# Own rows of the edge targets computed per window in the edge stage, in place of a table of three bf16 parts

## The edit

The projection makes the source half only; its addition of the bias moves from ScalarE's copy and the target half to one pass of VectorE, and `wtab` is no longer written there (the general path makes it for itself, as float32). The transposed normalised nodes are kept whole in the space of `keep`, feature by feature, with the nodes in their natural order (tile t holds nodes 125 t to 125 t + 124). In the edge stage ScalarE takes, for each window, the 32 columns of each of four strips out of it; TensorE multiplies them with the target weights into `p_win`, ahead of that window's sums; ScalarE copies the result to `win` as float32; and one float32 matmul per strip spreads it, with a float32 `hotT`, in place of three bf16 matmuls. As `keep` is taken, the product with `Wr` goes from `use_kv` to a table in DRAM, `hktab`, and the node stage loads it tile by tile. The routing counts positions in the new order of the nodes.

```diff
@@ -62,7 +62,8 @@
 
         tabs = Tables()
         tabs.gather = dram("gtab", [TROWS, GW])
-        tabs.window = dram("wtab", [TROWS, 3, 2 * D], BF16)
+        tabs.window = dram("wtab", [TROWS, 2 * D])
+        tabs.node = dram("hktab", [N, D])
         tabs.halves = dram("halves", [HR, 4 * 64], I16)
         tabs.key = dram("key", [RG * 128 * 128], U16)
...
-        early = keep[:, :, :].rearrange("p t d -> p (t d)")
+        early = turned(keep)
...
+        xT = early.rearrange("p (k n) -> p k n", k=2)
@@ -260,34 +251,24 @@
...
-            for s in range(TT + 2):
-                if s < TT:
-                    sp.wait_ge(s_gc, s + 1)
-                    for r in SPLIT:
-                        sp.dma_start(rows_g[r, s:s + 1, :], gs[r, s % 2:s % 2 + 1, :]).then_inc(s_stg[s % 2], 16)
-                t = s - 2
-                if t >= 0:
-                    sp.wait_ge(s_lo, t + 1)
-                    for r in SPLIT:
-                        sp.dma_start(rows_w[r, t:t + 1, :],
-                                     ws[r, t % 4:t % 4 + 1, :, :].rearrange("p s k d -> p s (k d)")
-                                     ).then_inc(s_stw[t % 4], 16)
-            for b in range(2):
-                sp.wait_ge(s_stg[b], 32 * (TT // 2))
+            for s in range(TT):
+                sp.wait_ge(s_gc, s + 1)
+                for r in SPLIT:
+                    sp.dma_start(rows_g[r, s:s + 1, :], gs[r, s % 4:s % 4 + 1, :]).then_inc(s_stg[s % 4], 16)
             for b in range(4):
-                sp.wait_ge(s_stw[b], 32 * ((TT - b + 3) // 4))
+                sp.wait_ge(s_stg[b], 32 * ((TT - b + 3) // 4))
 
@@ -323,28 +304,17 @@
             pool.wait_ge(s_prep, 4)
...
-            h = 0
-            for t in range(TT):
-                if t == FREE:
-                    pool.wait_ge(s_rowd, 16 * 5)
-                    pool.wait_ge(s_recd, 16 * 3)
-                pool.wait_ge(s_xT, t + 1)
-                pool.tensor_copy(keep[:, t:t + 1, 0:2 * P],
-                                 xT[:, t % 2, :, :].rearrange("p k n -> p (k n)").unsqueeze(1)).then_inc(s_kept, 1)
-                if t == GATHER0:
-                    pool.wait_ge(s_hist, 4)
-                    pool.wait_ge(s_recd, 16 * 3)
-                for _i in range(2):
-                    if t >= GATHER0 and h < NH:
-                        neighbours(h)
-                        h += 1
+            pool.wait_ge(s_hist, 4)
+            pool.wait_ge(s_recd, 16 * 3)
+            for h in range(NH):
+                if h % 2 == 0:
+                    pool.wait_ge(s_xT, GATHER0 + h // 2 + 1)
+                neighbours(h)
 
         @block.scalar
         def _(act):
             act.wait_ge(s_dv, 2)
             for r in (N, N + 75):
-                act.dma_start(tabs.window[r:r + 75, :, :].rearrange("r k d -> r (k d)"),
-                              zero[0:75, :].bitcast(BF16)).then_inc(s_zst, 16)
                 act.dma_start(tabs.gather[r:r + 75, 0:2 * D], zero[0:75, 0:2 * D]).then_inc(s_zst, 16)
@@ -376,35 +346,22 @@
                         act.wait_ge(s_norm, t - 1)
                     nc.scalar.activation(rstd[0:P, t % 2:t % 2 + 1], mv[0:P, t % 2, 1:2], ACT.Sqrt, bias=eps[0:P, :]
                                          ).then_inc(s_std, 1)
-                if 0 <= s < TT:
-                    act.wait_ge(s_mg, s + 1)
-                    if s >= 2:
-                        act.wait_ge(s_stg[s % 2], 32 * (s // 2))
-                    nc.scalar.copy(gs[0:P, s % 2, :], p_g[0:P, s % 2, :]).then_inc(s_gc, 1)
                 t = s + 2
                 if 0 <= t < TT:
                     act.wait_ge(s_T, t + 1)
-                    if t >= 2:
-                        act.wait_ge(s_mw, t - 1)
-                        act.wait_ge(s_kept, t - 1)
-                    nc.scalar.copy(xT[:, t % 2, :, :].rearrange("p k n -> p (k n)"), p_T[:, 0:2 * P]).then_inc(s_xT, 1)
-                if 0 <= s < TT:
-                    act.wait_ge(s_full, s + 1)
-                    if s >= 4:
-                        act.wait_ge(s_stw[s % 4], 32 * (s // 4))
-                    nc.scalar.copy(ws[0:P, s % 4, 0, :], wf[0:P, s % 2, :]).then_inc(s_hi, 1)
-                t = s - 1
-                if t >= 0:
-                    act.wait_ge(s_r1, t + 1)
@@ -503,25 +460,11 @@
                     if t >= 2:
                         dve.wait_ge(s_norm, t - 1)
                     V.bn_aggr(mv[0:P, t % 2, :], stats[0:P, t % 2, :]).then_inc(s_stats, 1)
-                t = s - 1
-                if 0 <= t < TT:
-                    dve.wait_ge(s_hi, t + 1)
-                    if t >= 2:
-                        dve.wait_ge(s_mid, t - 1)
-                        dve.wait_ge(s_lo, t - 1)
-                    V.tensor_tensor(r1[0:P, t % 2, :], wf[0:P, t % 2, :], ws[0:P, t % 4, 0, :], ALU.subtract
-                                    ).then_inc(s_r1, 1)
-                t = s - 2
-                if 0 <= t < TT:
-                    dve.wait_ge(s_mid, t + 1)
-                    V.tensor_tensor(ws[0:P, t % 4, 2, :], r1[0:P, t % 2, :], ws[0:P, t % 4, 1, :], ALU.subtract
-                                    ).then_inc(s_lo, 1)
                 if 0 <= s < TT:
-                    dve.wait_ge(s_mw, s + 1)
-                    if s >= 2:
-                        dve.wait_ge(s_hi, s - 1)
-                        dve.wait_ge(s_r1, s - 1)
-                    V.tensor_tensor(wf[0:P, s % 2, :], p_w[0:P, s % 2, :], bias4[0:P, 0, :], ALU.add).then_inc(s_full, 1)
+                    dve.wait_ge(s_mg, s + 1)
+                    if s >= 4:
+                        dve.wait_ge(s_stg[s % 4], 32 * (s // 4))
+                    V.tensor_tensor(gs[0:P, s % 4, :], p_g[0:P, s % 4, :], bias4[0:P, 0, :], ALU.add).then_inc(s_gc, 1)
@@ -561,13 +504,12 @@
             for s in range(-2, TT):
                 if s >= 0:
                     pe.wait_ge(s_xT, s + 1)
-                    for pt, c, done, free in ((p_g, 0, s_mg, s_gc), (p_w, 2, s_mw, s_full)):
-                        if s >= 2:
-                            pe.wait_ge(free, s - 1)
-                        for k in range(2):
-                            last = nc.tensor.matmul(pt[0:P, s % 2, :], xT[:, s % 2, k, :], w[:, k, c * D:(c + 2) * D],
-                                                    start=(k == 0), stop=(k == 1))
-                        last.then_inc(done, 1)
+                    if s >= 4:
+                        pe.wait_ge(s_gc, s - 3)
+                    for k in range(2):
+                        last = nc.tensor.matmul(p_g[0:P, s % 4, :], xT[:, k, s * P:(s + 1) * P], w[:, k, :],
+                                                start=(k == 0), stop=(k == 1))
+                    last.then_inc(s_mg, 1)
                 t = s + 2
                 if t < TT:
...
         hot = sb(st, "edge_hot", [128, 2, NS, WQ, W])
-        hotT = sb(st, "hotT", [128, 2, WQ * 128], BF16)
+        hotT = sb(st, "hotT", [128, 2, WQ * 128])
         rows = sb(st, "rows", [128, WQ * 128], BF16)
-        win = sb(st, "win", [128, 2, 3, 2 * D], BF16)
+        win = sb(st, "win", [128, 2, 2 * D])
         wres = sb(st, "wres", [128, 2, 2 * D])
...
         flag = sb(st, "flag", [1, 4])
+        hkst = sb(st, "hkst", [128, 2, D])
+        xnT = turned(keep)
+        xn_t = xnT.rearrange("p (k n) -> p k n", k=2)
+        xn_w = xnT[:, 0:2 * (TT * D // 2)].rearrange("p (k n) -> p k n", k=2)
+        own = sb(st, "own", [128, NS, 2, W])
+        rows_k = tabs.node.rearrange("(t p) d -> p t d", p=P)
         p_bc = ps(st, "p_bc", [128, NS, 512])
         p_win = ps(st, "p_win", [128, 2, 512])
@@ -712,13 +663,6 @@
                 return sp.value_load(ix.base_i[0:1, bass.ds(i + s * NWS, 1)], min_val=0, max_val=N)
 
             def load(i, b):
-                firsts = [base(s, i) for s in range(NS)]
-                if past(i, 2):
-                    sp.wait_ge(s_exp, 8 * i - 8)
-                    sp.sem_inc(s_turn)
-                for s in range(NS):
-                    sp.dma_start(win[s * W:(s + 1) * W, b, :, :], tabs.window[bass.ds(firsts[s], W), :, :]
-                                 ).then_inc(s_win[b], 16)
                 if past(i, 1):
                     sp.wait_ge(s_hotT, i)
                     sp.sem_inc(s_turn)
@@ -765,12 +709,28 @@
                         load(i + 1, 1 - b)
                     if not isinstance(i, int) or i <= PLAIN:
                         store(i - 1, 1 - b, j - 1 + b)
+            def node_rows(j, b, w):
+                sp.wait_ge(s_free, 2 * w + 3 - TT)
+                sp.sem_inc(s_turn)
+                for r in SPLIT:
+                    sp.dma_start(rows_k[r, bass.ds(w - TT, 1), :], hkst[r, b:b + 1, :]).then_inc(s_hk[b], 16)
             turn(0, 1)
-            with sp.Fori(1, PLAIN // 2) as j:
+            with sp.Fori(1, TT // 2) as j:
                 turn(j, 0)
                 turn(j, 1)
+            turn(TT // 2, 0)
+            turn(TT // 2, 1)
+            node_rows(TT // 2, 0, TT)
```

(163 more changed lines are left out.)

66 lines of the change are left out of this document (30 added, 36 removed).

## The computation

```python
xn = _layernorm(x)
def _coo_sum(rows, cols, msg_in, msg_out):
    msg_vect = relu(msg_in[rows] + msg_out[cols])
    return zeros_like(msg_out).at[rows].add(msg_vect)
msgs_1 = _coo_sum(src, dst, xn @ W1_1 + b1_1, xn @ W2_1 + b2_1)
msgs_2 = _coo_sum(dst, src, xn @ W1_2 + b1_2, xn @ W2_2 + b2_2)
h_2 = concat([msgs_1, msgs_2]) @ Wo + bo
h_1 = xn @ Wr + br
x = x + relu(h_1 + h_2) + attention(xn)     # attention: k, v and kv over all nodes, then q @ kv @ wo
x = x + experts(_layernorm(x))              # 8 experts, capacity 977
```

## Where the time went without the edit

| what | value |
|---|---|
| time, median of 3 executions | 3,049.43 us (3,046.52 to 3,049.58) |
| the profiled execution: its own time, its span | 3,053.34 us, 3,051.6 us |
| busy, share of the span: TensorE, VectorE, ScalarE, GpSimd | 70%, 68%, 42%, 60% |
| moved by DMA | 679.43 MB, 223 GB/s |
| window loads from `wtab` | 404 of 96.0 KB |
| gathers from `gtab` | 1,616 |

### Its profile

The page is one execution under the profiler, slowest core; times in us unless marked ns, Lnnn a source line. Parts: engine busy times, 40 slices in busy tenths (PEclk is TensorE's granted clock), DMA queues, the critical chain, the costliest instruction groups (busy, mean ns, idle before and its releaser), DMA issues. The chain is left out here.

```text
span 3051.6 us, 50981 instructions
## 1 busy us (share of the span) xinstructions
PE 2145.4 (70%) x12724; PEld 877.1 (29%) x12724; DVE 2069.6 (68%) x4105; ACT 1296.9 (42%) x1771; POOL 1827.6 (60%) x1971
## 2 busy tenths in 40 slices
PE   2994666666666666576666666666655984999997
PEld 1441111111111111111111111111112873676675
DVE  4785888888888777778777787767663664222222
ACT  1652544544445544444444444444442330333333
POOL 2532777777777777777777777777773431223222
PEclk7997888888888888888877787888896996999999
DMA  7666898898988889988898898988985662123320
GB/s 179 196 186 201 273 277 274 274 275 275 277 275 273 276 273 277 274 266 273 276 277 273 274 275 275 278 271 276 275 270 185 207 190 55 58 65 112 81 57 1
DMA packets 274920, 679.43 MB, mean 223 GB/s; under 512 B 75337, under 2 KB 112396, under 8 KB 274475
## 3 DMA queue, kind: packets, MB, share of 16 engines
q0 software_dynamic: 139360, 500.09, 53.8%
q1 hardware_dynamic: 116698, 172.88, 19.0%
q10 hardware_dynamic: 18792, 5.64, 0.8%
HBM read 592.97 MB, written 91.44 MB: 224 GB/s over the span
## 5 line engine op out<-in xcount | busy, mean ns | idle before, releaser
L786 POOL DMA_INDIRECT gb<-gtab,gidx x1616 | 1532.4, 948 | 529.4 <-issue 465.8
L1031 ACT ACTIVATE gb<-gb 128x1024 f32<-128x1024 f32 x808 | 853.9, 1057 | 1083.0 <-DVE gb L861 1044.0
L861 DVE TENSOR_TENSOR gb<-gb,p_bc 128x1024 f32<-128x1024 f32 x808 | 949.5, 1216 | 319.4 <-DMA gb<-gtab,gidx 294.3
L1097 PE MATMUL p_bc<-win,hotT 32*128 32x512 bf16 x4848 | 401.2, 441 | 643.3 <-DVE gb L861 617.1
L1111 PE MATMUL p_win<-gb,edge_hot 128*32 128x512 f32 x3232 | 555.5, 767 | 68.6 <-ACT gb L1031 64.7
L1097 PEld LDWEIGHTS p_bc<-win,hotT 32*128 32x128 bf16 x4848 | 96.9, 99 | 1057.5 <-DVE gb L861 946.3
L870 DVE SCALAR_TENSOR_TENSOR equal<-gb,p_op 128x512 bf16<-128x512 int16 x404 | 273.6, 677 | 0.0
L1785 POOL DMA_INDIRECT out<-y,slot_out x64 | 66.0, 1031 | 345.1 <-DVE y L1872 328.9
L1915 PE MATMUL p_y<-w,hT 128*128 128x256 f32 x1024 | 222.4, 379 | 0.7 <-ACT hT L1803 0.7
L1903 PE MATMUL p_hid<-tokT,w 128*128 128x512 f32 (+1 forms) x512 | 213.6, 578 | 0.9 <-DVE tokT L1841 0.9
L1915 PEld LDWEIGHTS p_y<-w,hT 128*128 128x128 f32 x1024 | 193.9, 190 | 27.5 <-ACT hT L1803 1.5
(11 more groups left out here) (260 smaller groups left out, 2189.6 us busy)
## 6 DMA issues: line engine op xcount, KB each, us to landing
win<-wtab SPq DMA_DIRECT2D x404, 96.0 KB
gb<-gtab,gidx POOLq DMA_INDIRECT x1616
msum<-wres SPq DMA_DIRECT2D x388, 64.0 KB
wtab<-ws SPq DMA_DIRECT2D x50, 336.0 KB
w<-in_L_ffn_w SPq DMA_DIRECT2D x16, 1024.0 KB, 6.4
rows<-relrows SPq DMA_DIRECT2D x404, 32.0 KB
gtab<-gs SPq DMA_DIRECT2D x50, 224.0 KB
nparts<-msum SPq DMA_DIRECT2D x50, 224.0 KB
```

The lines of the kernel that those rows point to most:

```text
L786: pool.indirect_dma_start(gb[:, c, s, :], None, tabs.gather, bass.IndirectOffsetOnAxis(gidx[:, b, s, c:c + 1], 0)).then_inc(s_g[c], 16)
L861: V.tensor_tensor(gb[:, c, u, 0:2 * D], gb[:, c, u, 0:2 * D], p_bc[:, u, :], ALU.add).then_inc(s_add, 1)
L1031: S.activation(gb[:, c, u, 0:2 * D], gb[:, c, u, 0:2 * D], ACT.Relu).then_inc(s_relu, 1)
L1097: last = T.matmul(p_bc[:, u, :], hotT[strip, b, c * 128:(c + 1) * 128], win[strip, b, k, :], start=(k == 0), stop=(k == 2))
```

## Timing with the edit

Slower: a run takes 1.5% more time than it did.

The changed kernel takes 3,095.14 us (median of 4 executions, 3,093.71 to 3,097.34) against 3,049.51 us for the kernel before in the same comparison (4 executions): a ratio of 1.0149, 95% interval 1.0132 to 1.0167. It is slower by 1.5%. The profiled execution took a span of 3,092.0 us against 3,051.6 us.

What follows compares the result with a forecast made beforehand. It took TensorE to bound the projection and GpSimd's gather issue the edge stage. From 3,049 us, 35 saved in the projection, no edge change and 4 lost in the nodes gave about 3,018 us, between 2,980 and 3,052.

Steps and rivals of the forecast that it cites:

- 35 us gained in the projection: Projection: dropping the target half, 4 of 8 matmul records per tile, was to save about 35 us, not all of 91.
- nothing lost in the edge stage: Edge stage: 404 fewer window loads, more TensorE and ScalarE work, GpSimd's issue not shortened: no change in time.
- 4 us lost in the nodes: Node stage: loading another row table by the same queue was to cost 4 us.
- about 5 us of slack before a buffer is needed again: Edge stage: about 5 us before a gather buffer is reused was to absorb 2 to 4 us of extra TensorE work.
- a tile of 2.3 us in place of 3.6: Projection: each tile was to take 2.3 us instead of 3.6, with VectorE's normalising and adding at about 1.9 us.
- a wait of 15 us for the gathered neighbours: End of projection: 49 neighbour gathers, about 1.37 us each, 67 us, starting at the ninth tile, were to leave this wait.
- 17 us for the lists: End of projection: VectorE turning all 49 neighbour gathers into lists, 0.345 us each, before the stage can close.
- Leaving out the window loads: Edge stage: 404 window loads go, which was not to shorten GpSimd's issue of gathers.
- The way to the slower side that was named: Edge stage: own-row matmuls ahead of sums delay gathers 0.8 us in 101 windows, about 3,099 us; slower overall: chance 0.14.

## Review

### Why the prediction was wrong

The change was forecast as faster, 3,018 us, with 35 us gained in the projection, nothing lost in the edge stage and 4 us lost in the nodes. It was slower, 3,095 us. The signs of two of the three terms were right, and all three sizes were wrong: the projection gave 75 us, the edge stage cost 62 us, the node stage 48 us.

**The main cause** of the slower time is that two engines which were not the busiest each became what a stage waits for. In the edge stage, ScalarE copies the columns of the next window's nodes behind a relu and an eviction. TensorE needs these columns for the own rows (the product that makes the next window's target rows), and runs them ahead of the sums that free GpSimd's gather buffer. It stood 2.2 us per window waiting for the copies and took another 2.7 us for the own rows (means over 101 windows; 2.4 and 3.35 us from 1500 to 2000 us). GpSimd, which had issued its gathers back to back, lost 62 us. In the node stage SyncE issues two more transfers per tile, at about 0.53 us each, and 49 tiles at 4.29 us in place of 3.31 lost 48 us. With the copies made earlier the kernel took 3,026.9 us, with the two transfers issued by ScalarE 3,051.9 us, and with both 2,986.5 us, 2.1% faster than before the change.

**The step that failed first: "about 5 us of slack before a buffer is needed again should hold the extra 2 to 4 us of TensorE".** It put the edge stage's loss at nothing, and both of its terms were off. The extra was 2.16 + 2.66 = 4.8 us per window over the stage, and 2.4 + 3.35 = 5.7 us from 1500 to 2000 us: only the matmuls were priced, not what they wait for, and the order of ScalarE's work in a window, which the diff shows, put the copies last. The slack, for which no row was given, was smaller. With half the own-row product left out, wait and product still took 2.16 + 1.35 = 3.5 us per window, and the first gather to the last took 2,049.9 us, against 2,039.9 before and 2,102.3 after, so 10 us were lost; with the copies early, 0.33 + 1.94 us, nothing was (2,033.7).

The windows of the changed kernel, sorted by wait and product, fit this. Measured from one own-row product to the next, the 15 windows with a wait under 1.5 us took 20.0 us (median); 20 windows with a wait of 2 us or more and a product of 1.9 us took 20.4; the 55 with such a wait and a product over 2.1 us took 20.95. In one of the windows with a long product TensorE was idle for 2.37 us, and the granted clock over the following 3.7 us was 0.50 (the 1.2 GHz level), with 1.06 us for one record of the own rows, where 0.59 us is the full rate. The long products all stood behind a wait of 2 us or more, but the wait alone does not settle it: at 439.66 us TensorE had been idle for 2.30 us, the granted clock was 1.00 (2.4 GHz) in that wait and over the product, and the product took 1.92 us.

```profile
439.66 1.92 PE L1087 MATMUL p_win<-ww,own 128*32 128x512 f32 x16 [2.30 <-ACT own L1011]
```

The Trainium skill, TensorE: Matmul & The Clock Gate, Part 1, describes these two levels and that idle time brings the lower. The trace shows both levels; that this wait by itself brought the lower it does not show.

**The step that failed second: the other row table in the node stage, "which I price at 4 us lost".** No row was given for that price, and the transfers per tile were not counted. SyncE issued six transfers per tile in 3.27 us while the tile took 3.31 us, so it was at its limit already, beside a TensorE that looked like the bound at 94.21 us busy in 100. Eight transfers take 4.34 us. That the bytes do not matter is shown: with the same loads issued by ScalarE the stage went from 210.3 to 167.3 us and DMA from 174 to 227 GB/s. The Trainium skill, DMA: Bandwidth & Descriptors, Issuing engines are not separate DMA queues, says that issuing from several engines saves only the time in which the sequencer starts a transfer, "which is usually small relative to the DMA itself". The trace agrees on what is saved, and not that it is small here: it was 43 us.

**The projection: right mechanism, wrong size.** 35 us were forecast, from a tile of 2.3 us in place of 3.6, a wait of 15 us for the gathered neighbours and 17 us for the lists. The wait was 12.7 us and the lists 13.9 us, near the forecast. The tile was mis-sized: from 80 to 100 us, at a granted clock of 1.00, TensorE was busy throughout and put through 64 matmul records, at six per tile, which is 1.9 us per tile; it stayed the bound, and VectorE, busy for 17.54 of these 20 us, ran beside it. Fifty tiles at 0.4 us are 20 us of the missing 40. Of the rest, the tile before had taken 3.7 us, not 3.6 (5 us), the wait and the lists came to 27 us, not 32, the first table product began 3 us sooner, and the first gather followed the last tile after 11.7 us in place of 17.5.

**What held.** Leaving out the window loads (404 of 96.0 KB, 39.7 MB) hardly shortens the edge stage: with both losses removed, first to last gather took 2,032 us against 2,040 before. The way to the slower side that was named, a gather waiting in each window because the own rows stand ahead of the sums, is what happened in the edge stage; it was priced at 0.8 us per window and came to 0.6. That its time, 3,099 us, lies near the measured one is chance: it had only 4 us lost in the nodes and half the gain in the projection.

**Open.** The edge stage's end to the first node product is 5 to 6 us longer and the routing 3 us longer, in the changed kernel and in the one with both edits; neither was tried apart. With both edits the node stage is still about 10 us longer than before (172.1 against 162.4 us), and 5 us longer with the transfers alone moved to ScalarE (167.3); the cause is not known. Nor is it known why the clock fell behind 55 of the waits of 2 us or more and not behind the other 20.

### What to carry to other kernels

When work is moved into a stage that another engine bounds, price the whole chain that the new work joins, with what feeds it and where that stands in the feeder's own order, and not only its busy time; a later place in the list of instructions of a half-idle ScalarE cost 68 us here. Count the transfers per turn on each issuing queue and compare them with the turn's length before adding one: at 0.53 us each, SyncE was full at six in 3.3 us, and no row of busy time shows it. A saving of bytes in a stage bounded by GpSimd's issue is worth little: 39.7 MB of loads less were worth at most 8 us of 2,040 here.

### What the runs showed of the hardware

SyncE issued a transfer every 0.53 us or so, whether it carried 112 KB or 13 KB. Two transfers per tile moved from SyncE's queue to ScalarE's let the same bytes run at 227 GB/s in place of 174, with ScalarE busy only 37 us in 100.

The own-row product of 16 records took 1.92 us at the full granted clock and up to 3.64 us where the clock was at its lower level. In the changed kernel all 55 products over 2.1 us followed an idle TensorE of 2 us or more, but 20 products behind such a wait took 1.9 us. With the copies moved ahead the wait was 1.8 us shorter per window and the product, unexpected, 0.7 us (means over 101 windows). The spread and the sums took 114 us more there over the stage, with a mean granted clock of 0.88 in place of 0.92 from 200 to 2230 us, and still the kernel was 68 us faster than the changed one.
